# Region scratch for the experts, a joined return and norm, and time steps finished on VectorE

**Profiler page.** How to read it: one execution, slowest core, us unless ns; L and a number is a source line. 1 busy time by engine, 2 the same in 40 slices (tenths; PEclk the granted TensorE clock), 3 DMA queues, 4 the chain that set the end, 5 groups by cost and what they waited for, 6 DMA issues and landing times.

```text
span 1627.7 us, 23266 instructions
## 1 busy us (share of the span) xinstructions
PE 1349.1 (83%) x8030; PEld 726.5 (45%) x8030; DVE 1207.4 (74%) x1758; ACT 1019.7 (63%) x1710; POOL 932.5 (57%) x484
## 2 busy tenths in 40 slices
PE   6748159666757888988888888999999999999987
PEld 2315058622222333333333355555555555555553
DVE  2983235338678999899999588888888888888862
ACT  4424035378934555455555378888888888888863
POOL 0340534300498999898997256555555565666640
PEclk9877579788779999999999899999999999999999
DMA  2004422210133333334452111111111111111100
GB/s 66 0 1 74 151 60 61 79 37 2 34 92 102 104 90 104 101 107 131 124 175 75 42 33 40 34 40 34 40 34 40 31 38 32 47 40 34 40 20 26
DMA packets 73576, 98.24 MB, mean 60 GB/s; under 512 B 13250, under 2 KB 34932, under 8 KB 73204
## 3 DMA queue, kind: packets, MB, share of 16 engines
q1 hardware_dynamic: 71156, 92.03, 21.5%
q0 software_dynamic: 2304, 4.74, 0.9%
HBM read 63.67 MB, written 10.00 MB: 45 GB/s over the span
## 4 chain that ended last, share of the span: by engine, by line
PE 47%; DVE 11%; ACT 11%; issue 7%; POOL 2%; DMA 0%; DVEq 0%; SPq 0%; ACTq 0%; POOLq 0%
PE at_two L1637 6%; DVE ssm_state L1316 6%; PE glu_bank L1573 5%; PE ssm_bank L990 4%; PE at_one L1733 4%; DVE ssm_seen L1325 4%; ACT home_dt L1842 4%; PE glu_bank L1554 4%; PE at_two L1615 3%; PE at_two L1667 3%; PE at_one L1645 3%; PE glu_bank L1599 2%; PE ssm_bank L1024 2%; POOL ssm_dbu L1219 1%; PE ssm_bank L987 1%
## 5 line engine op out<-in xcount | busy, mean ns | idle before, releaser
L1852 POOL TENSOR_TENSOR at_direct<-at_direct,home_u 128x1024 f32<-128x1024 f32 x64 | 151.0, 2359 | 277.7 <-DVE home_u L1943 277.7
L1219 POOL TENSOR_TENSOR ssm_dbu<-ssm_dtu,ssm_b_all 128x1024 f32<-128x1024 f32 x128 | 297.8, 2362 | 0.1
L1135 ACT ACTIVATE ssm_bank<-home_dt,ssm_decay 128x512 f32<-128x512 f32 x256 | 174.5, 690 | 155.6 <-DVE ssm_state L1316 155.6
L990 PE MATMUL ssm_bank<-ssm_seen,ident 128*128 128x512 f32 x512 | 248.6, 610 | 26.2 <-DVE ssm_seen L1325 22.8
L1316 DVE TENSOR_TENSOR_SCAN ssm_state<-ssm_bank,ssm_dbu 128x512 f32<-128x512 f32 x128 | 147.8, 1205 | 21.1 <-POOL ssm_dbu L1219 12.6
L1316 DVE TENSOR_TENSOR_SCAN ssm_state<-ssm_bank,ssm_carry,ssm_dbu 128x512 f32<-128x512 f32 x128 | 155.7, 1265 | 9.8 <-ACT ssm_bank L1135 9.8
L990 PEld LDWEIGHTS ssm_bank<-ssm_seen,ident 128*128 128x128 f32 x512 | 97.0, 195 | 145.9 <-issue 86.1
L1637 PE MATMUL at_two<-home_u,at_hs 128*128 128x512 f32 x256 | 127.6, 622 | 7.6 <-ACT at_kT L1780 5.5
L1857 POOL TENSOR_TENSOR home_z<-home_z,at_inv 128x1024 f32<-128x1024 f32 x64 | 121.4, 1897 | 18.6 <-DVE at_inv L1954 18.6
L1980 DVE TENSOR_REDUCE at_peak<-at_scores 128x8 f32<-128x1024 f32 x64 | 78.2, 1222 | 62.2 <-PE at_scores L1700 51.0
L1863 POOL TENSOR_TENSOR at_direct<-at_direct,at_rnorm 128x1024 f32<-128x1024 f32 x64 | 121.8, 1903 | 0.2
(11 more groups left out here) (242 smaller groups left out, 3160.1 us busy)
## 6 DMA issues: line engine op xcount, KB each, us to landing
ssm_b_all<-ssm_b_rows SPq DMA_DIRECT2D x128, 256.0 KB, 3.3
at_v_mix<-at_v SPq DMA_DIRECT2D x112, 128.0 KB, 2.4
ssm_c_all<-ssm_b_rows SPq DMA_DIRECT2D x40, 256.0 KB, 4.3
at_hs<-branch SPq DMA_DIRECT2D x64, 128.0 KB, 2.4
moe_w<-in_moe_w SPq DMA_DIRECT2D x16, 256.0 KB, 5.3
moe_to_experts<-moe_empty SPq DMA_DIRECT2D x10, 258.0 KB, 7.8
moe_slot_rows<-moe_to_experts SPq DMA_DIRECT2D x10, 258.0 KB, 2.9
x<-in_x SPq DMA_DIRECT2D x8, 256.0 KB, 3.6
```

What stands on the lines that cost most here:

```text
L990: last = nc.tensor.matmul(bank[Y0 + half][:], ident[:], seen[:, n % 2, half], start=False, stop=n == STATES - 1)
L1135: nc.scalar.activation(bank[DA0 + half][:], chunk_of(dt[:, half], t), ACT.Exp, scale=decay[:, half, n:n + 1]).then_inc(r[f"da{half}"], 1)
L1219: nc.gpsimd.tensor_tensor(dbu[:, i % RING], dtu[:, t % 2], b_all[:, i % B_RING:i % B_RING + 1, :].broadcast_to([P, 2, CH]), ALU.mult).then ...
L1852: nc.gpsimd.tensor_tensor(direct[:, n % TURNED], direct[:, n % TURNED], crossed[n % 2], ALU.add).then_inc(s["added"], 1)
```

**Starting point.**

- three timed runs: 1629.8 us median, 1624.53 to 1631.06
- the profiled execution: 1629.46 us, its span 1627.7 us
- busy, share of the span: TensorE 1349.1 us (83%), VectorE 1207.4 (74%), ScalarE 1019.7 (63%), GpSimd 932.5 (57%)
- granted TensorE clock, mean: 0.928 of full speed

**Reference program.**

```python
x = L0_attn_h                                        # (4, 1024, 128)
x = x + _L0_attn_ref(_layernorm(x), ...)             # two gated recurrences (min GRU)
x = x + _L0_ffn_ref(_layernorm(x), ...)              # top-1 mixture of 8 experts
x = x + _L1_attn_ref(_layernorm(x), ...)             # rmsnorm, Mamba, rmsnorm, MLP
x = x + _L1_ffn_ref(_layernorm(x), ...)              # 2 layers of local attention and GLU

def _L0_ffn_ref(x, router_w, router_b, W1, b1, W2, b2):
    logits = xf @ router_w + router_b
    top1 = jnp.argmax(logits, axis=-1)
    h = jax.nn.gelu(jnp.einsum('td,edf->etf', xf, W1) + b1[:, None, :], approximate=False)
    y_all = jnp.einsum('etf,efd->etd', h, W2) + b2[:, None, :]
    return each token's row of y_all for its own expert

# in Mamba, the time steps:
dt = jax.nn.softplus(jnp.einsum('blr,dr->bld', dt, dt_proj_w) + dt_proj_b)
```

**Modification.**

- The experts' scratch becomes eight regions of 4,096 + 128 rows, one for each expert, and eight spare blocks. A token's slot is its region's start plus its rank, which needs only the chunks up to its own. So norm, routing, ranks, slots and scatters run as one pipeline over the chunks. Instead of clearing the whole scratch, 128 rows behind each region's last row are filled, at addresses that SyncE reads from SBUF, and each block is loaded on its own from an address that is read in the same way.
- The experts' weights and constants are loaded during the recurrence.
- Loading the results, turning them, adding them to x and the next norm become one pipeline (`return_and_norm`); ScalarE's four passes for each chunk (square, two logarithms, exponential) stay as they were.
- The bias of the time steps is a ninth row of the matmul; VectorE reads the bank and adds ScalarE's logarithm in one instruction, after the logarithm; GpSimd's addition goes away, and its first product of time step and input no longer waits for all chunks.

```diff
+def return_and_norm(nc, mem, name, source, into, rms_into, loads):
...
+            for t in range(CHUNKS_IN):
+                if t >= RING:
+                    sp.wait_ge(back, t - RING + 1)
+                    sp.wait_ge(returned[t % RING], 16 * (t // RING))
+                sp.dma_start(rows[:, t % RING], results[t * CH:(t + 1) * CH].rearrange("(j p) d -> p j d", p=P)
+                             ).then_inc(returned[t % RING], 16)
+            for to, of in loads:
+                sp.dma_start(to, of).then_inc(loaded, 16)
...
+        @block.tensor
+        def _(pe):
+            for i in range(CHUNKS_IN + 2):
+                t = lagging(i, 0)
+                if t is not None:
+                    pe.wait_ge(returned[t % RING], 16 * (t // RING + 1))
+                    if t >= RING:
+                        pe.wait_ge(logged, t - RING + 1)
+                    for j in range(CH // P):
+                        last = nc.tensor.transpose(bank[RING + t % RING][:, j * P:(j + 1) * P], rows[:, t % RING, j],
+                                                   ident[:])
+                    last.then_inc(back, 1)
+                t = lagging(i, 1)
+                if t is not None:
+                    pe.wait_ge(added, t + 1)
+                    if t >= RING:
+                        pe.wait_ge(through, t - RING + 1)
+                    nc.tensor.matmul(bank[t % RING][:], centre[:], source[:, cols(t)], start=True, stop=True
+                                     ).then_inc(centred, 1)
+                t = lagging(i, 2)
+                if t is not None:
+                    pe.wait_ge(squared, t + 1)
+                    nc.tensor.matmul(bank[RING + t % RING][:], mean[:], square[:, t % RING], start=True, stop=True
+                                     ).then_inc(variance, 1)
...
+        @block.vector
+        def _(dve):
+            for i in range(CHUNKS_IN + 2):
+                t = lagging(i, 0)
+                if t is not None:
+                    dve.wait_ge(back, t + 1)
+                    nc.vector.tensor_tensor(source[:, cols(t)], source[:, cols(t)], bank[RING + t % RING][:], ALU.add
+                                            ).then_inc(added, 1)
+                t = lagging(i, 2)
+                if t is not None:
+                    dve.wait_ge(rooted, t + 1)
+                    nc.vector.tensor_tensor(rms_into[:, cols(t)], bank[t % RING][:], rstd[:, t % RING, 1], ALU.mult)
+                    nc.vector.tensor_tensor(into[:, cols(t)], bank[t % RING][:], rstd[:, t % RING, 0], ALU.mult
+                                            ).then_inc(through, 1)
+    nc.all_engine_barrier()
...
+def gru_and_experts(nc, mem, dram):
...
+        min_gru(nc, mem, dram, loads)
+        nc.all_engine_barrier()
+        experts(nc, mem, dram, w)
...
             sp.wait_ge(s["cleared_tile"], 1)
-            for n in range(2 * PAIRS):
-                sp.dma_start(group_of(to_experts, n), empty[:]).then_inc(s["cleared"], 16)
...
+            for n in range(SPARE_BLOCKS // GROUP):
+                at = E * REGION + n * GROUP * P
+                sp.dma_start(to_experts[at:at + GROUP * P].rearrange("(j p) d -> p j d", p=P), empty[:]
+                             ).then_inc(s["cleared"], 16)
+            sp.wait_ge(s["filled_to"], 1)
             for e in range(E):
...
+                at = sp.value_load(fill_start[0:1, e:e + 1], min_val=0, max_val=E * REGION - P)
+                sp.dma_start(to_experts[bass.ds(at, P)], empty[:, 0]).then_inc(s["filled"], 16)
+            sp.wait_ge(s["cleared"], 16 * (SPARE_BLOCKS // GROUP))
+            sp.wait_ge(s["filled"], 16 * E)
+            sp.wait_ge(s["start"], 1)
             sp.wait_ge(s["scattered"], 16 * TOKEN_TILES)
             for n in range(2 * PAIRS):
                 if n >= 2:
                     sp.wait_ge(s["columns_turned"], n - 1 + PRIME)
                     sp.wait_ge(s["owned"], n - 1)
-                sp.dma_start(slot_rows[:, n % 2], group_of(to_experts, n)).then_inc(loaded[n % 2], 16)
+                for j in range(GROUP):
+                    at = sp.value_load(block_start[0:1, n * GROUP + j:n * GROUP + j + 1], min_val=0,
+                                       max_val=E * REGION + (SPARE_BLOCKS - 1) * P)
+                    sp.dma_start(slot_rows[:, n % 2, j], to_experts[bass.ds(at, P)]).then_inc(loaded[n % 2], 16)
...
+            for i in range(LAST_CHUNK + 4):
+                t = chunks(i, 0)
+                if t is not None:
+                    if t >= 2:
+                        pe.wait_ge(s["normed"], t - 1)
+                    nc.tensor.matmul(bank[t % 2][:], centre[:], x[:, t * CH:(t + 1) * CH], start=True, stop=True
+                                     ).then_inc(s["centred"], 1)
+                t = chunks(i, 1)
+                if t is not None:
+                    pe.wait_ge(s["squared"], t + 1)
+                    if t >= 1:
+                        pe.wait_ge(s["logged"], t)
+                    nc.tensor.matmul(bank[VARIANCE][:], mean[:], square[:, t % 2], start=True, stop=True
+                                     ).then_inc(s["variance"], 1)
+                t = chunks(i, 2)
+                if t is not None:
+                    pe.wait_ge(s["normed"], t + 1)
+                    if t >= 1:
+                        pe.wait_ge(s["biased"], t)
+                    for j in range(PER):
+                        last = nc.tensor.matmul(bank[LOGITS][:, j * E:(j + 1) * E], normed[:, t % 2, j * P:(j + 1) * P],
+                                                router[:], start=True, stop=True)
+                    last.then_inc(s["logits"], 1)
+                    if t >= 2:
+                        pe.wait_ge(s["rows"], t - 1)
+                    for j in range(PER):
+                        last = nc.tensor.transpose(bank[TURN + t % 2][:, j * P:(j + 1) * P],
+                                                   normed[:, t % 2, j * P:(j + 1) * P], ident[:])
+                    last.then_inc(s["turned"], 1)
+                t = chunks(i, 3)
+                if t is not None:
+                    pe.wait_ge(s["earlier"], t + 1)
+                    if t >= 1:
+                        pe.wait_ge(s["placed"], t)
+                    nc.tensor.matmul(bank[RANK][:, 0:(PER + 1) * E].rearrange("p (j e) -> p e j", e=E), ones[:],
+                                     earlier[:, t % 2], start=True, stop=False, skip_group_check=True)
+                    nc.tensor.matmul(bank[RANK][:, 0:PER * E].rearrange("p (j e) -> p e j", e=E), before[:],
+                                     chosen[:, t % 2, :, 1:], start=False, stop=True, skip_group_check=True
+                                     ).then_inc(s["ranked"], 1)
+            pe.wait_ge(s["rows"], LAST_CHUNK + 1)
+            pe.wait_ge(s["fills"], 1)
...
-            for n in range(TOKEN_TILES):
-                nc.gpsimd.indirect_dma_start(to_experts, bass.IndirectOffsetOnAxis(slots[:, n:n + 1], 0),
-                                             rows[:, n], None).then_inc(s["scattered"], 16)
+            pool.wait_ge(s["cleared_tile"], 1)
+            for t in range(LAST_CHUNK + 1):
+                pool.wait_ge(s["rows"], t + 1)
+                pool.wait_ge(s["slots"], t + 1)
+                for n in range(t * PER, (t + 1) * PER):
+                    nc.gpsimd.indirect_dma_start(to_experts, bass.IndirectOffsetOnAxis(slots[:, n:n + 1], 0),
+                                                 rows[:, n], None).then_inc(s["scattered"], 16)
...
+            for i in range(1, LAST_CHUNK + 4):
+                t = chunks(i, 1)
+                if t is not None:
+                    dve.wait_ge(s["rooted"], t + 1)
+                    if t >= 2:
+                        dve.wait_ge(s["turned"], t - 1)
+                    nc.vector.tensor_tensor(normed[:, t % 2], bank[t % 2][:], rstd[:, t % 2], ALU.mult
+                                            ).then_inc(s["normed"], 1)
+                t = chunks(i, 2)
+                if t is not None:
+                    dve.wait_ge(s["logits"], t + 1)
...
+                    nc.vector.tensor_tensor_scan(earlier[:, t % 2].rearrange("p e j -> p (e j)"),
+                                                 going[:].rearrange("p e j -> p (e j)"),
+                                                 chosen[:, t % 2].rearrange("p e j -> p (e j)"), 0.0,
+                                                 ALU.mult, ALU.add).then_inc(s["earlier"], 1)
+                    if t < LAST_CHUNK:
+                        dve.wait_ge(s["earlier"], t + 1)
+                        nc.vector.tensor_copy(chosen[:, (t + 1) % 2, :, 0], earlier[:, t % 2, :, PER]
+                                              ).then_inc(s["carried"], 1)
+                t = chunks(i, 3)
+                if t is not None:
+                    dve.wait_ge(s["ranked"], t + 1)
+                    nc.vector.tensor_tensor(placed[:], bank[RANK][:, 0:PER * E].rearrange("p (j e) -> p j e", e=E),
```

(94 more changed lines are left out.)

304 lines of the change are left out of this document (149 added, 155 removed).

**Effect.** The edit saved 1.5% of the run time.

The changed kernel takes 1604.33 us (median of 4 runs, 1602.26 to 1606.96), the kernel before 1629.98 us (4 runs, 1624.53 to 1631.06): the ratio is 0.985 with a 95% interval of 0.9835 to 0.987. 25.65 us are saved where 36 were forecast. The profiled execution of the changed kernel is the longest of its four (1606.96 us).

The account below looks back on a forecast made before the run. Where the change acts, a few serial stages, each waiting for the one before, were taken to bound the kernel. Savings of 25 + 8 + 3 = 36 us gave 1594 us, between 1581 and 1609.

Parts of the forecast that it names:

- The scatters earlier: Recurrence to experts: scatters start after first chunk, experts near 192 us instead of 215 plus 2; about 25 us saved.
- The separate loads: Just before the experts start: 2 us more until four separate loads of slot rows land.
- The feared slow case: Slot loads: each of 40 dynamic loads holds SyncE's queue 4 us, costing 81 us, ending near 1675; slower 0.02.
- The join: Return of the results and next norm: joined, 40 us fall to 32 us; about 8 us saved.
- the pace: Joined return and norm: stays near 2.6 us a chunk, ScalarE's four passes, so 21 us.
- The time steps: After ScalarE's last logarithm: VectorE does the sum in about 1.4 us, product done earlier; about 3.3 us saved.

**Why the prediction came out near, and where 10 us of it went.**

The forecast was 1594 us, 36 us saved: 25 by starting the experts earlier, 8 by joining the return of the results with the next norm, 3.3 in the time steps. Measured were 1604.33 us, 25.65 us saved (ratio 0.985, 95% interval 0.9835 to 0.987). Direction and main mechanism were right: the saving is that of the scatters, which start after the first chunk instead of after all eight, 24.2 us behind the recurrence's end instead of 51.3. The shortfall has two causes: the join saved nothing where 8 us were forecast, and the way to the first expert matmul behind the first slot load grew by 5.7 us where no growth was forecast.

**The scatters earlier: right, by errors that cancel.** The forecast had 17 to 18 us from the end of the recurrence to the first slots, then 46 us of scatters stretched by their feeding, then 4 us of fills, together 67 to 68. Measured are 24.2 us, 40.5 us of scatters at an even 1.26 us each, and 2.1 us: 66.8. That the sum fits is luck: GpSimd was never starved, so its own pace sets the stage, the eight fills (168.50 to 177.30) run beside the scatters, and what these two saved the way to the first slots took back. Some 2.3 us of that way go with TensorE's clock (last section); why it is longer than forecast beyond that was not taken apart. The first slot load is issued at 188.35 instead of 215.35 us.

**The separate loads: a term put at nothing.** The forecast gave the first slot loads 2 us to land, with read addresses as without, and let the experts start then. But TensorE turns the rows of two groups before its first expert matmul, so eight loads stand in a row on SyncE, each 1.1 us (0.27 to 0.29 for reading the address, 0.34 to 0.37 for the issue, the rest register instructions and gaps): from the first load to the first matmul it is 10.93 us against 5.25. With the second group's four loads issued from ScalarE's queue it is 7.51 us and the kernel takes 1600.52 us, 3.8 us less. The feared slow case, each such load holding the queue for 4 us, did not come: at 1.1 us, a group of four takes less than the 8.66 us that the experts take for a group on average, and from the first matmul to the last scatter it is 92.68 us, as before (92.67).
The Trainium skill, "DMA: Bandwidth & Descriptors", section on latency and other measured facts, gives about 600 ns as the floor of such a read (`tensor_load`); SyncE's 40 reads in the changed kernel, 0.27 to 0.37 us, lie below it, so the measurement decides.

**The join: the step that failed.** The forecast had the 40 us of return and norm fall to 32: 11 us of barrier, landing and first chunk, and 21 us at a pace of 2.6 us a chunk. From the last scatter's end to the last normalised chunk it is 41.66 us, and 41.07 before; with the join undone, 41.05. Two things ate the gain, the first of them almost all that the forecast missed.

First, the join moved the return loads from inside the experts' block to behind its end. At that end GpSimd drains for 5.94 us. Before, this ran beside the loads; now the loads wait for it: from the last scatter to the first return load it is 8.46 us against 1.33. The page shows nothing of it, since a drain is no busy time. The 11 us that the forecast allowed from the stored results to the first normalised chunk are 18.5 us (293.27 to 311.78): 7.1 to the first return load, 5.94 of them the drain, and 11.4 behind it. With GpSimd drained twice in earlier stretches the last drain falls to 0.70 us, that wait to 3.21, and the kernel to 1596.45 us, so the price hangs on the scatters since the last drain, 0.083 us for each. In the stretch from the last scatter to the last normalised chunk this gives back 4.5 us (37.18 instead of 41.66).
The Trainium skill, "VectorE: DVE Perf Modes", section "The DRAIN you can't avoid", names beside VectorE's own drains only such of about 12 ns, constant, on all five engines, from the pre- and postamble. At this barrier only SyncE's, 0.01 us, is of that size: VectorE's takes 0.70 us, ScalarE's 1.17, TensorE's 1.19 and GpSimd's, behind 72 indirect DMAs, 5.94. So for the end of a block the measurement decides.

Second, the pace, which the forecast's sum hides: from the first to the last normalised chunk it is 21.8 us, near the 21 forecast, but that was eight times 2.6, where seven turns and one pair of multiplications stand; at 2.55 us a turn they would take about 19.1 by my estimate (7 x 2.55 + 1.3). ScalarE's four passes need 2.55 us a chunk, but VectorE adds a chunk only after the two multiplications of an earlier one, which wait for ScalarE's exponential; the added chunk must then be centred by TensorE before ScalarE may square it. This ring of waits through three engines takes 2.94 us a chunk. With the multiplications one chunk later the ring is broken, ScalarE runs at 2.55, from the first to the last normalised chunk it is 18.6 us, the stretch from the first return load to the last normalised chunk falls from 33.20 to 29.78 us, and the kernel takes 1599.82 us. So the forecast of the pace was right for ScalarE alone and wrong for the order in which VectorE's program puts its work.

**The time steps: right.** From the last logarithm to the first scan step it is 4.03 us against 7.40, 3.4 us saved where 3.3 were forecast.

**The sum.** From the recurrence's end to the first expert matmul 20.7 us were saved where 25 were forecast, 4.3 short, and the join is 8.6 short (0.6 us longer instead of 8 shorter), 13 us together. The two profiles that these stretches come from lie 22.5 us apart, 13.5 short of the forecast; the medians are 10.4 short, since the changed kernel's profile is the longest of its four. With the drains moved and the loads on two queues the kernel takes 1593.11 us: the two mendings add (11.2 us, against 7.9 and 3.8 alone). That it meets the forecast of 1594 is partly luck: the join's pace is not mended in it, and its attention layers, which no edit touches, took 5.5 us less than in the changed kernel's profile. What stays open: the timed gains over the changed kernel with early drains (7.9 us), with the join undone (2.8 us) and with two chunks returned beside the drain (7.0 us) are 3.4, 2.2 and 5.1 us larger than the stretch from the last scatter to the last normalised chunk gives; in the profiles the rest lies in stretches that the edits leave alone and that vary by such sums.

**What to carry to other kernels.**

When work moves across a barrier, look at what the barrier itself waits for: an engine's draining does not show as busy time, and it costs nothing only while other work covers it. Before joining two pipelines follow the ring through all engines in their program order, since an engine that is idle for two fifths of the time, as VectorE was here, still sets the pace when its next instruction stands behind a wait. And where one large load becomes several with addresses that are read, count how many stand in a row before the first consumer may start, not how many make one group.

**What the runs showed that I had not expected.**

GpSimd's drain costs 0.083 us for each indirect DMA of 128 rows issued since its last drain (5.94 us after 72, 2.67 after 32, 0.70 after 8), though all 72 had landed and SyncE had seen their semaphore.

The same instructions differ by 2 us between runs where TensorE's clock does. From the recurrence's end to the first scatter the changed kernel needs 24.15 us in its profile and 21.88 us in the run with VectorE's two multiplications of the join a chunk later, which is the same program up to there. In a window of four microseconds (busy us of TensorE, its weight loads, VectorE, ScalarE and GpSimd, then the granted clock, share and rate of DMA), the changed kernel:

```profile
135.00:139.00 4.00, 4.00 (x13) 2.89 (x13) 2.18 (x9) 1.67 (x4) 0.00 (x0) 0.50 0.00 0
```

and the other run:

```profile
135.00:139.00 4.00, 3.21 (x18) 2.03 (x16) 2.17 (x9) 2.36 (x5) 0.00 (x0) 1.00 0.00 0
```

One falls back from 2.4 to 1.2 GHz (a granted clock of 0.50 all through 135 to 139 us) in the middle of the same matmuls, the other stays at 2.4; from 127 to 131 us TensorE was busy for 2.95 us in the one and 2.81 us in the other, at 0.63 and 0.61, and from 131 to 135 us for 2.90 at 0.80 and 3.04 at 1.00. And from the last scan step to the end, attention that no edit touches, the profiles have 729 to 735 us: TensorE is busy for 688.05 us before and 687.75 after, 685.32 with the join undone and 683.42 with early drains and two queues together, for 6,054 or 6,055 matmuls each and a mean granted clock of 0.99 in all. Why the same matmuls differ by up to 4.6 us was not tried; it means that a difference of a few us between two of these runs is to be read from its own stretch, not from the whole.
